# Prelude and attention joined into one program part, with the value weights folded inside the first tiles

## The chip, the cores and the metric

The kernel runs on one core of a Trainium2 chip. The metric is the device time of one execution in microseconds (us); lower is better. The engines work side by side, each through its own instruction stream in order: TensorE (PE, matrix products into PSUM), VectorE (DVE), ScalarE (ACT), GpSimd (POOL) and SyncE (SP, which here issues every DMA). They meet only at semaphores.

## What is computed

```python
x = x + xattn(layernorm(x), ctx_768, Wq, Wkv, Wproj, bproj)    # x: 32 x 64 x 256, ctx: 32 x 1601 x 192
x = x + attn(layernorm(x), ...)      # a selective state-space layer
x = x + ffn(layernorm(x), ...)       # eight mixed experts
# xattn: q = x @ Wq, (k, v) = y @ Wkv, 16 heads of 64
#        out = softmax(q k^T / 8) v, heads joined, @ Wproj + bproj
```

The change touches the first line alone, the cross attention of 64 rows against 1601 context rows in each of 32 batches.

## The kernel before

**Algebra.** Keys and values are never formed. The queries of a head go through the key weights (WkS), so scores are products of 192-long queries with the context itself. On the value side the probabilities gather context rows, and the value weights (WvS) are multiplied into the output weights (Wproj) once: Wvp, 24 blocks of 128 by 256, "the fold". Most products run as three float16 products of high and low halves, so almost each tensor is split into a rounded half and the rest.

**Prelude** (lines 162 to 237, a block of its own with its own semaphores). SP loads x, ident, the bias, WvS, Wproj, Wq and the key weights. VectorE takes LayerNorm statistics (L79), GpSimd the reciprocal root (L102), VectorE scales the 16 row blocks (L97), TensorE transposes them (L110), ScalarE keeps them (L116). VectorE adds the bias to X (L194). ScalarE and VectorE split the key weights (L231, L197). Then come the 24 fold products, each one over TensorE (L224), ScalarE (L236) and VectorE (L203), through two PSUM banks. A float32 product appears as two instructions. At the end of the block the engines meet.

**Attention block** (from line 322). A pair is two batches; each pair has 16 tiles G of 128 rows (two heads by 64 queries), 256 tiles in all. A batch's context comes in 8 pieces over 3 staging buffers (SP `load`, L334 to L343); GpSimd cuts each piece in two instructions into halves (`cut`, L372 to L384). Before the first tile the queries of pair 0 are made: two `q_half` (L401), copied (L501) and subtracted (L559), then eight `qk_group` (L411), copied (L508) and subtracted (L568), all through the one bank psM. The first `score` waits for all eight groups and for eight cut pieces.

**One tile.** TensorE: `score(G)` (L427, 20 products), then `turn_o(G-3)` (L449), `gather(G-2)` (L440, L441), then projection or queries of the next pair. VectorE: maximum (L576, L578), the high half `ph` of the exponentials (L585). ScalarE: the exponential (L517). GpSimd: the low half `pl` (L392), then a cut. SP: transposes ph and pl by DMA (L352, L354), then issues one context load. score(G+1) waits for the exponential of G; pl(G) must be done before the exponential of G+1. Each engine runs these in one written order:

```python
for G in range(NT):                       # SP
    if G >= 2:
        sp.wait_ge(summed, G - 1)
    sp.wait_ge(hi_kept, G + 1)
    sp.dma_start_transpose(hT[G % 2][:, :, :], ph[:, :]).then_inc(hi_turned, 16)
    sp.wait_ge(lo_kept, G + 1)
    sp.dma_start_transpose(lT[G % 2][:, :, :], pl[:, :]).then_inc(lo_turned, 16)
    if G + PIECES + 2 < B * PIECES:
        load(G + PIECES + 2)
```

Of the kernel before, what the change touches and what calls it, by code (L numbers as in the profile page):

```python
# [21 lines left out]
P = 128  # L22
# [129 lines left out]
def attention(nc, a, sem, tensor_in, psum, X, ident, nhalf, xT):  # L152
    with ExitStack() as ctx:
# [8 lines left out]
        with ExitStack() as cs:  # L162
            sbs = tensor_in(cs)
            WvS = sbs("WvS", [P, HP, 3, P])
            Wpr = sbs("Wpr", [P, HP, C])
            Wk32 = sbs("Wk32", [P, HP, 2, 2 * P])
            wk_hi = sem("wk_hi")
            bpr = sbs("bpr", [P, C])
            x_in, w_in = sem("x_in"), sem("w_in")
            half_set, wvp_hi, wvp_done, wvp_kept, bias_in, wrap = (  # L170
                sem("half_set"), sem("wvp_hi"), sem("wvp_done"), sem("wvp_kept"), sem("bias_in"), sem("wrap"))
            ln = LayerNorm(nc, cs, "ln1", X, ident, psum, xT, nhalf)
            block = cs.enter_context(nc.Block())

            @block.sync
            def _(sp):
                sp.dma_start(X[:, :, :], a["x"].rearrange("(n p) c -> p n c", p=P)).then_inc(x_in, 16)
                sp.dma_start(ident[:, :], a["ident"]).then_inc(x_in, 16)
                sp.dma_start(bpr[:, :], a["bproj"].partition_broadcast(P)).then_inc(bias_in, 16)
                sp.dma_start(WvS[:, :, :, :], a["WvS"]).then_inc(w_in, 16)  # L180
                sp.dma_start(Wpr[:, :, :], a["Wproj"].rearrange("(g p) n -> p g n", p=P)).then_inc(w_in, 16)
                sp.dma_start(Wq[:, :, :], a["Wq"].rearrange("(k p) n -> p k n", p=P)).then_inc(w_in, 16)
                sp.dma_start(Wk32[:, :, :, :], a["WkS"]).then_inc(w_in, 16)
                sp.wait_ge(w_in, 64)

            @block.vector
            def _(dve):
                dve.memset(nhalf[:, :], -0.5).then_inc(half_set, 1)
                dve.wait_ge(x_in, 32)
                ln.vector(dve)  # L190
                dve.wait_ge(bias_in, 16)
                dve.wait_ge(ln.normed, NPAIR)

                dve.tensor_tensor(X[:, :, :], X[:, :, :], bpr[:, :][:, None, :].to_broadcast([P, NPAIR, C]), ALU.add)  # L194
                dve.wait_ge(w_in, 64)
                dve.wait_ge(wk_hi, 1)
                dve.tensor_tensor(WkS[:, 1, :, :, :], Wk32[:, :, :, :], WkS[:, 0, :, :, :], ALU.subtract)  # L197
                for g in range(HP):
                    for s in range(3):
                        n = 3 * g + s  # L200
                        k = 2 * g + s if s < 2 else H + g
                        dve.wait_ge(wvp_hi, n + 1)
                        dve.tensor_tensor(Wvp[:, 1, k, :], bank(psum, 2 + n % 2, C), Wvp[:, 0, k, :],  # L203
                                          ALU.subtract).then_inc(wvp_kept, 1)

            @block.gpsimd
            def _(pool):
                pool.wait_ge(half_set, 1)
                ln.gpsimd(pool)
                pool.wait_ge(ln.kept, 1)  # L210

                pool.tensor_copy(xT[:, :, B * T:B * T + PAIR_TOK], xT[:, :, 0:PAIR_TOK]).then_inc(wrap, 1)

            @block.tensor
            def _(pe):
                pe.wait_ge(x_in, 32)
                ln.tensor(pe)
                pe.wait_ge(w_in, 64)
                for g in range(HP):
                    for s in range(3):  # L220
                        n = 3 * g + s
                        if n >= 2:
                            pe.wait_ge(wvp_kept, n - 1)
                        pe.matmul(bank(psum, 2 + n % 2, C), WvS[:, g, s, :], Wpr[:, g, :],  # L224
                                  start=True, stop=True).then_inc(wvp_done, 1)

            @block.scalar
            def _(act):
                ln.scalar(act)
                act.wait_ge(w_in, 64)  # L230
                act.activation(WkS[:, 0, :, :, :], Wk32[:, :, :, :], ACT.Copy).then_inc(wk_hi, 1)  # L231
                for g in range(HP):
                    for s in range(3):
                        n = 3 * g + s
                        act.wait_ge(wvp_done, n + 1)
                        act.activation(Wvp[:, 0, 2 * g + s if s < 2 else H + g, :], bank(psum, 2 + n % 2, C),  # L236
                                       ACT.Copy).then_inc(wvp_hi, 1)

# [29 lines left out]
        rden = sb("rden", [P, 4])  # L268
        psS = psum[:, 0:2048]
# [3 lines left out]
        psM = bank(psum, 7)  # L273

# [50 lines left out]
        def _(sp):  # L325
# [19 lines left out]
            for K in range(PIECES + 2):  # L345
                load(K)
            sp.wait_ge(pad_set, 2)
            for G in range(NT):
                if G >= 2:
# [4 lines that stand above are left out]
                sp.dma_start_transpose(lT[G % 2][:, :, :], pl[:, :]).then_inc(lo_turned, 16)  # L354
                if G + PIECES + 2 < B * PIECES:
                    load(G + PIECES + 2)

        @block.gpsimd
        def _(pool):
# [26 lines left out]
            for K in range(PIECES + 1):  # L386
                cut(K)
            for G in range(NT):
                pool.wait_ge(hi_kept, G + 1)
                if G:  # L390
                    pool.wait_ge(lo_turned, 16 * G)
                pool.tensor_tensor(pl[:, 0:J], prob[:, :], ph[:, 0:J], ALU.subtract).then_inc(lo_kept, 1)  # L392
                if G + PIECES + 1 < B * PIECES:
                    cut(G + PIECES + 1)

        @block.tensor
        def _(pe):
            def q_half(pair, half):
                for g in range(4):
                    for k in range(2):  # L400
                        ins = pe.matmul(psM[:, g * P:(g + 1) * P],  # L401
                                        Wq[:, k, (4 * half + g) * P:(4 * half + g + 1) * P],
                                        xT[:, k, pair * PAIR_TOK:(pair + 1) * PAIR_TOK],
                                        start=(k == 0), stop=(k == 1))
                ins.then_inc(q_done, 1)

            def qk_group(g):
                for c in range(2):
                    for h2 in range(2):
                        for n, (w, q) in enumerate([(0, 0), (0, 1), (1, 0)]):  # L410
                            ins = pe.matmul(psM[:, (2 * c + h2) * P:(2 * c + h2 + 1) * P],  # L411
# [40 lines left out]
            def project(p, tt):  # L452
                pe.wait_ge(o_kept, 16 * p + HP + tt + 1)
                if tt == 0 and p:
                    pe.wait_ge(x_added, p)
# [6 lines left out]
            q_half(0, 0)  # L462
            pe.wait_ge(q_kept, 1)
            q_half(0, 1)
            pe.wait_ge(q_kept, 2)
# [31 lines left out]
        def _(act):  # L497
            def q_copy(n):
                half = n % 2
                act.wait_ge(q_done, n + 1)  # L500
                act.activation(qT[:, 0, 4 * half:4 * half + 4, :], psM.rearrange("p (g t) -> p g t", g=4),  # L501
                               ACT.Copy).then_inc(q_hi, 1)

            def qk_high(n):
                p, g = divmod(n, HP)
                act.wait_ge(qk_done, n + 1)
                for c in range(2):
                    ins = act.activation(Q[p % 2][:, c, :, 2 * g * T:(2 * g + 2) * T].rearrange("p b (h t) -> p h b t", h=2),  # L508
                                         psM[:, 2 * c * P:(2 * c + 2) * P].rearrange("p (h b t) -> p h b t", h=2, b=2),
# [26 lines left out]
            q_copy(0)  # L536
            q_copy(1)
            for g in range(HP):
                qk_high(g)
            for G in range(NT + BEHIND + 1):  # L540
                p, t = divmod(G, 16)
                if G < NT:
# [5 lines left out]
                if t < 10 and p + 1 < NPAIR:  # L548
                    if t < 2:
                        q_copy(2 * p + 2 + t)  # L550
                    else:
                        qk_high(HP * (p + 1) + t - 2)

        @block.vector
        def _(dve):
            def q_low(n):
                half = n % 2
                dve.wait_ge(q_hi, n + 1)
                dve.tensor_tensor(qT[:, 1, 4 * half:4 * half + 4, :], psM.rearrange("p (g t) -> p g t", g=4),  # L559
                                  qT[:, 0, 4 * half:4 * half + 4, :], ALU.subtract).then_inc(q_kept, 1)  # L560

            def qk_low(n):
                p, g = divmod(n, HP)
                dve.wait_ge(qk_hi, n + 1)
                for c in range(2):
                    hi, lo = (Q[p % 2][:, s, :, 2 * g * T:(2 * g + 2) * T].rearrange("p b (h t) -> p h b t", h=2)
                              for s in (c, 2 + c))
                    ins = dve.tensor_tensor(lo, psM[:, 2 * c * P:(2 * c + 2) * P].rearrange("p (h b t) -> p h b t", h=2, b=2),  # L568
# [41 lines left out]

            dve.memset(ph[:, J:], 0.0).then_inc(pad_set, 1)
            dve.memset(pl[:, J:], 0.0).then_inc(pad_set, 1)
            q_low(0)
            q_low(1)
            for g in range(HP):
                qk_low(g)
            for G in range(NT + BEHIND + 3):
                p, t = divmod(G, 16)
                if G < NT:
                    maximum(G)  # L620
                    high(G)
# [5 lines left out]
                if t < 10 and p + 1 < NPAIR:  # L627
                    if t < 2:
                        q_low(2 * p + 2 + t)
                    else:  # L630
                        qk_low(HP * (p + 1) + t - 2)
                if t == 4 and p:
                    dve.wait_ge(projected, HP * p)
                    dve.tensor_tensor(X[:, p - 1, :], psP, X[:, p - 1, :], ALU.add).then_inc(x_added, 1)
# [946 lines left out]
```

## Time and profile before

| | |
|---|---|
| runs | 2924.23, 2925.8, 2928.66 us; median 2925.8 |
| profiled execution | 2926.03 us, of which span 2924.2 |
| prelude, 0 to 54.5 us | PE busy 22.26, DVE 30.57, ACT 18.12, POOL 3.50 |
| first queries, 54.5 to 85.3 | PE 15.16, DVE 7.69, ACT 6.46, POOL 20.28 |
| tiles 0 to 7, 85.3 to 144.2 | PE 56.99 of 58.9 |
| tiles 8 to the end of attention, 144.2 to 2108 | PE 1955.44 of 1963.8 |
| the rest, 2108 to 2924 | PE 611.90 of 816 |

A stretch in which one engine is busy nearly all the time is bound by it; where none is, the time lies in hand-overs or transfers. Times are from the span's start. The granted clock is TensorE's, 1.00 for full speed (2.4 GHz) and 0.50 for half.

### The profile page before, as it was taken

The numbers are of one execution on the slowest core, as the hardware profiler recorded it, in microseconds if no ns is written. First come the engines' busy times: TensorE is split into PE (matmuls) and PEld (weight loads), VectorE is DVE, ScalarE is ACT, GpSimd is POOL, SyncE is SP. The second block draws the span as 40 slices with busy tenths as digits, with TensorE's granted clock in tenths as the row PEclk, the third lists the DMA queues.
The fourth block names the chain that finished last, engine by engine and source line by source line (L and its number), as shares of the span: only waits on it lengthen the run. The fifth ranks groups of instructions, "written<-read, shape, count | busy, mean of one in ns | idle before, by whom it ended". The sixth has DMA issues, their size and how long they took to land. (4 is left out here: it accounts for less than half of the span.)

```text
span 2924.2 us, 60260 instructions
## 1 busy us (share of the span) xinstructions
PE 2661.8 (91%) x24068; PEld 1685.6 (58%) x24068; DVE 1813.2 (62%) x3623; ACT 1257.5 (43%) x2480; POOL 1792.1 (61%) x1466
## 2 busy tenths in 40 slices
PE   4899999999999999999999999999755587769998
PEld 2566666666666666666666666666522221446665
DVE  4566565666656666565665656566545599546665
ACT  3334333333433334343333434333336588246665
POOL 2676676767667676676767667676312488345553
PEclk8899999999999999999999999999978799889999
DMA  4676676767667676677767677676420000011211
GB/s 150 131 165 149 153 162 146 163 147 158 156 153 160 144 165 149 156 158 149 158 150 162 149 154 166 142 162 152 108 50 0 11 1 1 25 45 53 61 53 46
DMA packets 952966, 348.25 MB, mean 119 GB/s; under 512 B 877200, under 2 KB 922896, under 8 KB 952432
## 3 DMA queue, kind: packets, MB, share of 16 engines
q1 hardware_dynamic: 952688, 344.41, 51.5%
q8 instruction: 191, 3.13, 0.4%
q14 instruction: 87, 0.71, 0.1%
HBM read 122.02 MB, written 4.19 MB: 43 GB/s over the span
## 5 line engine op out<-in xcount | busy, mean ns | idle before, releaser
L392 POOL TENSOR_TENSOR pl<-prob,ph 128x1601 f16<-128x1601 f32 x256 | 826.9, 3230 | 617.2 <-DVE ph L585 506.6
L427 PE MATMUL psum<-yT,Q 128*128 128x512 f16 (+1 forms) x5120 | 912.8, 333 | 3.5 <-ACT prob L517 1.9
L517 ACT ACTIVATE prob<-psum,nb 128x1601 f32<-128x1601 f32 x256 | 408.7, 1596 | 1067.5 <-DVE nb L578 1013.8
L440 PE MATMUL psum<-yN,hT 128*128 128x384 f16 (+1 forms) x3328 | 836.5, 326 | 0.3 <-DMA lT<-pl 0.3
L441 PE MATMUL psum<-yN,lT 128*128 128x192 f16 (+1 forms) x3328 | 815.3, 246 | 0.0
L427 PEld LDWEIGHTS psum<-yT,Q 128*128 128x128 f16 x5120 | 441.6, 97 | 466.4 <-issue 3.7
L576 DVE TENSOR_REDUCE mx<-psum 128x1 f32<-128x1024 f32 (+1 forms) x512 | 507.2, 991 | 215.8 <-PE psum L427 213.2
L585 DVE CAST ph<-prob 128x1601 f16<-128x1601 f32 x256 | 264.8, 1034 | 452.8 <-ACT prob L517 452.8
L440 PEld LDWEIGHTS psum<-yN,hT 128*128 128x128 f16 (+1 forms) x3328 | 325.1, 98 | 199.7 <-issue 0.5
L441 PEld LDWEIGHTS psum<-yN,lT 128*128 128x128 f16 (+1 forms) x3328 | 325.8, 98 | 2.9
L1506 DVE COPY W<-psum 128x1024 f32<-128x1024 f32 x128 | 156.8, 1225 | 117.4 <-PE psum L1381 115.9
L384 POOL TENSOR_TENSOR yN<-stage,yN 128x768 f16<-128x768 f32 (+1 forms) x128 | 175.0, 1368 | 10.3
L1471 ACT ACTIVATE W<-psum 128x1024 f32<-128x1024 f32 x128 | 131.2, 1025 | 108.9 <-PE psum L1381 104.5
L1045 ACT ACTIVATE h<-hs,dec 128x512 f32<-128x512 f32 x256 | 166.6, 715 | 22.6 <-POOL hs L1070 21.3
L1014 DVE SCALAR_TENSOR_TENSOR h<-psum,Bb,h 128x512 f32<-128x512 f32 x256 | 173.7, 745 | 4.1 <-PE psum L1083 1.7
L1070 POOL TENSOR_SCALAR hs<-h 128x512 f32<-128x512 f32 x256 | 155.1, 615 | 30.1 <-DVE h L1014 23.3
L458 PE MATMUL psum<-Wvp,OT 128*128 128x256 f16 x1152 | 146.8, 272 | 0.4 <-DVE OT L608 0.4
L1350 POOL CAST whi<-xT 128x512 f16<-128x512 f32 x64 | 39.1, 611 | 159.7 <-ACT xT L1467 159.7
L523 ACT ACTIVATE Olo<-psum,rden 128x192 f32<-128x192 f32 x256 | 107.7, 421 | 58.0 <-PE psum L441 57.6
L1381 PE MATMUL psum<-Gbd,whi 32*128 32x256 f16 x2048 | 98.1, 276 | 31.5 <-DVE W L1506 30.1
L411 PE MATMUL psum<-qT,WkS 128*128 128x128 f16 x1536 | 111.1, 224 | 12.2 <-DVE Q L568 10.8
L458 PEld LDWEIGHTS psum<-Wvp,OT 128*128 128x128 f16 x1152 | 110.0, 97 | 20.0 <-DVE OT L608 0.7
(158 smaller groups left out, 3372.3 us busy)
## 6 DMA issues: line engine op xcount, KB each, us to landing
stage<-in_ctxN SPq DMA_DIRECT2D x96, 384.0 KB
wnat<-in_WF SPq DMA_DIRECT2D x32, 512.0 KB, 4.2
stage<-in_ctxT SPq DMA_DIRECT2D x32, 400.5 KB
stage<-in_ctxT SPq DMA_DIRECT2D x64, 200.2 KB
stage<-in_ctxT SPq DMA_DIRECT2D x32, 400.0 KB
stage<-in_ctxT SPq DMA_DIRECT2D x64, 200.0 KB
hT<-ph SPq DMA_TRANSPOSE x256, 3.4
lT<-pl SPq DMA_TRANSPOSE x256, 3.4
```

The source lines that it names most:

```text
L384: pool.tensor_tensor(N_[0:r, m:m + w, CTX:], v, N_[0:r, m:m + w, 0:CTX], ALU.subtract).then_inc(piece_cut, 1)
L392: pool.tensor_tensor(pl[:, 0:J], prob[:, :], ph[:, 0:J], ALU.subtract).then_inc(lo_kept, 1)
L427: ins = pe.matmul(psS[:, lo:hi], Q[p % 2][:, q, b, tt * P:(tt + 1) * P], yT[b][:, y, lo:hi], start=(n == 0), stop=(n == 4))
L440: pe.matmul(psO[:, 0:2 * CTX], hT[G % 2][0:k, n, :], yN[b][0:k, n, :], start=(n == 0), stop=False)
L441: ins = pe.matmul(psO[:, 0:CTX], lT[G % 2][0:k, n, :], yN[b][0:k, n, 0:CTX], start=False, stop=(n == JN - 1))
L458: ins = pe.matmul(psP, OT[:, o, k, :], Wvp[:, w, k, :], start=(tt == 0 and n == m == 0), stop=(tt == HP - 1 and n == m == 2))
L517: act.activation(prob[:, :], psS[:, 0:J], ACT.Exp, bias=nb[:, G % 2:G % 2 + 1], scale=SCALE, accum_out=den[:, G % 4:G % 4 + 1]).then_inc(e ...
L576: dve.tensor_reduce(mx[:, m + n:m + n + 1], psS[:, lo:hi], AX_X, ALU.max).then_inc(maxed, 1)
L585: dve.tensor_copy(ph[:, 0:J], prob[:, :]).then_inc(hi_kept, 1)
L1014: dve.scalar_tensor_tensor(h2[g][:, :], psU[g], Bb[:, g, t:t + 1], h1[g][:, :], ALU.mult, ALU.add).then_inc(h2_done, 1)
L1045: act.activation(h1[g][:, :], hs[g][(t + 1) % 2][:, :], ACT.Copy, scale=dec[:, g, t:t + 1]).then_inc(h1_done, 1)
L1506: dve.tensor_copy(mixed_out(st, 2 * v + 1), mixed_in(1)).then_inc(kept_odd, 1)
```

## The change

The prelude's block goes; its steps move into the attention's block.

- SP issues x and ident, then context pieces 0 to 2, the key weights, Wq, and pieces 3 to 9 (each of these waits for a cut), then the bias and the first fold's inputs. Its loads no longer wait for the prelude's end.
- GpSimd cuts piece 0, takes the reciprocal root, cuts pieces 1 to 8, and then adds the bias to X, which was VectorE's.
- The first queries go through four free banks in place of psM; ScalarE converts the key weights in two halves, VectorE subtracts them in eight parts.
- The fold has no large buffers any more. Tile G below 8 does group G: SP loads three strips behind the tile's context load, for the next tile; TensorE makes two products behind score and turn_o and a third behind gather; ScalarE copies the first two ahead of the exponential; VectorE subtracts. The first projection waits for the whole fold.
- The copy of the first columns to the end of xT (L212) is dropped; that room holds strips.
- x's scaled rows, the key weights and the bias lie in buffers of the attention that are not in use yet.

```diff
+            def load_fold(g):
+                if g:
+                    sp.wait_ge(wvp_done, 2 * g)
+                sp.dma_start(vstrip[0][:, 0:2 * P].rearrange("p (s n) -> p s n", s=2), a["WvS"][:, g, 0:2, :]).then_inc(fold_in, 16)
+                sp.dma_start(vstrip[1][:, 0:P], a["WvS"][:, g, 2, :]).then_inc(fold_in, 16)
+                sp.dma_start(Wpr[:, :], a["Wproj"][g * P:(g + 1) * P, :]).then_inc(fold_in, 16)
+
+            sp.dma_start(X[:, :, :], a["x"].rearrange("(n p) c -> p n c", p=P)).then_inc(x_in, 16)
+            sp.dma_start(ident[:, :], a["ident"]).then_inc(x_in, 16)
+            for K in range(RING):
                 load(K)
+            sp.dma_start(Wk32, a["WkS"].rearrange("p g h n -> p (g h n)")).then_inc(wk_in, 16)
+            sp.dma_start(Wq[:, :, :], a["Wq"].rearrange("(k p) n -> p k n", p=P)).then_inc(w_in, 16)
+            for K in range(RING, PIECES + 2):
+                load(K)
+            sp.dma_start(bpr, a["bproj"].partition_broadcast(P)).then_inc(bias_in, 16)
+            load_fold(0)
...
                 if G + PIECES + 2 < B * PIECES:
                     load(G + PIECES + 2)
+                if G + 1 < HP:
+                    load_fold(G + 1)
...
-            for K in range(PIECES + 1):
+            cut(0)
+            pool.wait_ge(half_set, 1)
+            ln.gpsimd(pool)
+            for K in range(1, PIECES + 1):
                 cut(K)
+            pool.wait_ge(bias_in, 16)
+            pool.wait_ge(ln.normed, NPAIR)
+            pool.tensor_tensor(X[:, :, :], X[:, :, :], bpr[:, None, :].to_broadcast([P, NPAIR, C]), ALU.add).then_inc(x_biased, 1)
...
+            def fold_pair(g):
+                pe.wait_ge(fold_in, 48 * (g + 1))
+                if g:
+                    pe.wait_ge(wvp_kept, 2 * g)
+                for s in range(2):
+                    ins = pe.matmul(psV[:, s * C:(s + 1) * C], vstrip[0][:, s * P:(s + 1) * P], Wpr[:, :], start=True, stop=True)
+                ins.then_inc(wvp_done, 1)
+
+            def fold_rest(g):
+                pe.wait_ge(wvp_kept, 2 * g + 1)
+                pe.matmul(psV[:, 0:C], vstrip[1][:, 0:P], Wpr[:, :], start=True, stop=True).then_inc(wvp_done, 1)
+
+            pe.wait_ge(x_in, 32)
+            ln.tensor(pe)
+            pe.wait_ge(ln.kept, 1)
+            pe.wait_ge(w_in, 16)
+            for half in range(2):
+                q_half(0, half, bank(psum, half))
             for g in range(HP):
-                if g:
-                    pe.wait_ge(qk_lo, g)
-                qk_group(g)
+                pe.wait_ge(wk_hi, g // 4 + 1)
+                pe.wait_ge(wk_lo, g + 1)
+                if g in (0, 3):
+                    pe.wait_ge(q_kept, g // 3 + 1)
+                if g >= 4:
+                    pe.wait_ge(qk_lo, g - 3)
+                qk_group(g, bank(psum, (2 + g) % 4))
...
                     turn_o(G - BEHIND - 1)
+                if G < HP:
+                    fold_pair(G)
                 if BEHIND <= G < NT + BEHIND:
                     gather(G - BEHIND)
+                if G < HP:
+                    fold_rest(G)
...
+            ln.scalar(act)
+            act.wait_ge(wk_in, 16)
+            for half in range(2):
+                w = slice(2048 * half, 2048 * half + 2048)
+                act.activation(wk_flat[:, 0, w], Wk32[:, w], ACT.Copy).then_inc(wk_hi, 1)
+                q_copy(half, bank(psum, half))
             for g in range(HP):
-                qk_high(g)
+                qk_high(g, bank(psum, (2 + g) % 4))
             for G in range(NT + BEHIND + 1):
                 p, t = divmod(G, 16)
+                if G < HP:
+                    fold_pair_high(G)
                 if G < NT:
                     exponentials(G)
...
+            ln.vector(dve)
+            for half in range(2):
+                wk_low(4 * half)
+                q_low(half, bank(psum, half))
+                for g in range(4 * half + 1, 4 * half + 4):
+                    wk_low(g)
             for g in range(HP):
-                qk_low(g)
+                qk_low(g, bank(psum, (2 + g) % 4))
             for G in range(NT + BEHIND + 3):
                 p, t = divmod(G, 16)
                 if G < NT:
                     maximum(G)
+                    if G < HP:
+                        fold_pair_low(G)
                     high(G)
                     reciprocal(G)
...
```

## Rows read from the trace of the kernel before

**Rows 1.** The page, busy tenths of TensorE in 40 slices.

```profile
PE   4899999999999999999999999999755587769998
```

**Rows 2.** Timeline to 78 us (start, duration, engine, line), and one DMA issue.

```profile
19.25 5.49 DVE L97 TENSOR_SCALAR ln_xn<-X,ln_mean,ln_rstd 128x256 f32<-128x256 f32 x16 [3.09 <-POOL ln_rstd L102]
25.29 1.03 PE L224 MATMUL psum<-Wpr,WvS 128*128 128x256 f32 x4
25.98 3.63 ACT L231 ACTIVATE WkS<-Wk 128x4096 f16<-128x4096 f32 x1
29.72 4.43 DVE L197 TENSOR_TENSOR WkS<-Wk,WkS 128x4096 f16<-128x4096 f32 x1 [0.44 <-ACT WkS L231]
54.90 2.02 PE L401 MATMUL psum<-xT,Wq 128*128 128x128 f32 x16 [1.20 <-PEq L162]
59.15 0.86 POOL L372 CAST yT<-stage 128x801 f16<-128x801 f32 x1 [36.82 <-DMA stage<-in_ctxT]
77.02 0.54 POOL L384 TENSOR_TENSOR yN<-stage,yN 65x192 f16<-65x192 f32 x1
...
Wk<-in_WkS SPq DMA_DIRECT2D x1, 2048.0 KB, 16.3
```

**Rows 3.** Timeline, last query-key group, first score, first exponential.

```profile
82.18 1.46 PE L411 MATMUL psum<-qT,WkS 128*128 128x128 f16 x12 [1.54 <-DVE Q L568]
83.68 0.66 ACT L508 ACTIVATE Q<-psum 128x256 f16<-128x256 f32 x2 [2.34 <-PE psum L411]
84.37 0.76 DVE L568 TENSOR_TENSOR Q<-psum,Q 128x256 f16<-128x256 f32 x2 [2.24 <-ACT Q L508]
85.27 4.88 PE L427 MATMUL psum<-yT,Q 128*128 128x512 f16 x20 [1.63 <-DVE Q L568]
91.23 1.60 ACT L517 ACTIVATE prob<-psum,nb 128x1601 f32<-128x1601 f32 x1 [6.90 <-DVE nb L578]
```

**Rows 4.** Timeline, VectorE and GpSimd at once: second LayerNorm, then L748.

```profile
2114.36 0.85 DVE L97 TENSOR_SCALAR ln_xn<-X,ln_mean,ln_rstd 128x256 f32<-128x256 f32 x1
2114.38 0.69 POOL L662 COPY xT<-xT 128x512 f32<-128x512 f32 x1 [2.64 <-ACT xT L116]
...
2206.92 6.02 DVE L748 TENSOR_TENSOR x<-xs,x 128x512 f16<-128x512 f32 x2 [4.58 <-ACT x L858]
```

**Rows 5.** Timeline of one tile, 118 to 129 us.

```profile
118.78 1.60 ACT L517 ACTIVATE prob<-psum,nb 128x1601 f32<-128x1601 f32 x1 [3.78 <-DVE nb L578]
120.49 1.00 DVE L585 CAST ph<-prob 128x1601 f16<-128x1601 f32 x1 [1.75 <-ACT prob L517]
121.60 3.23 POOL L392 TENSOR_TENSOR pl<-prob,ph 128x1601 f16<-128x1601 f32 x1 [1.02 <-DVE ph L585]
121.64 3.56 PE L427 MATMUL psum<-yT,Q 128*128 128x512 f16 x20
124.86 1.44 SPq L354 DMA_TRANSPOSE lT<-pl  x1
126.34 0.58 SPq L341 DMA_DIRECT2D stage<-in_ctxN  x1
128.48 0.83 PE L411 MATMUL psum<-qT,WkS 128*128 128x128 f16 x12
```

**Rows 6.** DMA issues (KB, us to landing), then half a microsecond's DMA share, GB/s.

```profile
out<-X SPq DMA_DIRECT2D x16, 128.0 KB, 2.3
lT<-pl SPq DMA_TRANSPOSE x256, 3.4
...
128.50:129.00 0.50, 0.50 (x12) 0.50 (x10) 0.50 (x3) 0.32 (x1) 0.00 (x0) 1.00 0.91 369
129.00:129.50 0.50, 0.50 (x8) 0.34 (x6) 0.49 (x4) 0.25 (x2) 0.42 (x1) 1.00 0.39 154
```

**Rows 7.** Timeline, the eighth exponential and the ninth score.

```profile
141.29 1.60 ACT L517 ACTIVATE prob<-psum,nb 128x1601 f32<-128x1601 f32 x1 [3.78 <-DVE nb L578]
144.16 3.56 PE L427 MATMUL psum<-yT,Q 128*128 128x512 f16 x20
```

**Rows 8.** Windows: busy PE, PEld, DVE, ACT, POOL; granted clock; DMA share, GB/s.

```profile
30.00:31.00 1.00, 0.00 (x0) 0.00 (x0) 1.00 (x1) 0.17 (x1) 0.00 (x0) 0.50 0.00 0
88.00:89.00 1.00, 1.00 (x6) 0.42 (x5) 0.05 (x1) 0.00 (x0) 0.00 (x0) 1.00 0.00 0
```

More of the change, by code:

```diff
@@ L159, in attention @@
         Wvp = sb("Wvp", [P, 2, 3 * HP, C], F16)
[L162 to L237, printed above, removed]
@@ L268, in attention @@
         rden = sb("rden", [P, 4])
+        Wpr = sb("Wpr", [P, C])
+        vstrip = [xT[:, k, B * T:] for k in range(2)]
+        Wk32 = Q[1][:, :, :, :].rearrange("p s b n -> p (s b n)").bitcast(F32)
+        bpr = yN[1][:, :, :].rearrange("p n c -> p (n c)")[:, 0:2 * C].bitcast(F32)
+        xn = Q[0][:, :, :, :].rearrange("p s b n -> p (s b n)").bitcast(F32).rearrange("p (n c) -> p n c", c=C)
+        ln = LayerNorm(nc, ctx, "ln1", X, ident, psum, xT, nhalf, xn)
+        x_in, w_in, wk_in, bias_in = sem("x_in"), sem("w_in"), sem("wk_in"), sem("bias_in")
+        half_set, wk_hi, wk_lo, x_biased = sem("half_set"), sem("wk_hi"), sem("wk_lo"), sem("x_biased")
+        fold_in, wvp_done, wvp_hi, wvp_kept = sem("fold_in"), sem("wvp_done"), sem("wvp_hi"), sem("wvp_kept")
         psS = psum[:, 0:2048]
@@ L273, in attention @@
         psM = bank(psum, 7)
+        psV = bank(psum, 4)
+        wk_flat = WkS[:, :, :, :, :].rearrange("p w g h n -> p w (g h n)")
         loaded = [sem(f"loaded{i}") for i in range(RING)]
@@ L397, in _, with q_half @@
         def _(pe):
-            def q_half(pair, half):
+            def q_half(pair, half, ps=psM):
                 for g in range(4):
                     for k in range(2):
-                        ins = pe.matmul(psM[:, g * P:(g + 1) * P],
+                        ins = pe.matmul(ps[:, g * P:(g + 1) * P],
                                         Wq[:, k, (4 * half + g) * P:(4 * half + g + 1) * P],
@@ L405, in q_half, with qk_group @@
                 ins.then_inc(q_done, 1)
-            def qk_group(g):
+            def qk_group(g, ps=psM):
                 for c in range(2):
@@ L410, in qk_group @@
                         for n, (w, q) in enumerate([(0, 0), (0, 1), (1, 0)]):
[L411 removed]
+                            ins = pe.matmul(ps[:, (2 * c + h2) * P:(2 * c + h2 + 1) * P],
                                             WkS[:, w, g, h2, c * P:(c + 1) * P], qT[:, q, g, :],
@@ L453, in project @@
                 pe.wait_ge(o_kept, 16 * p + HP + tt + 1)
-                if tt == 0 and p:
-                    pe.wait_ge(x_added, p)
+                if tt == 0:
+                    if p:
+                        pe.wait_ge(x_added, p)
+                    else:
+                        pe.wait_ge(wvp_kept, 2 * HP)
                 for n, k in enumerate((2 * tt, 2 * tt + 1, H + tt)):
@@ L497, in _, with q_copy, qk_high @@
         def _(act):
-            def q_copy(n):
+            def q_copy(n, ps=psM):
                 half = n % 2
                 act.wait_ge(q_done, n + 1)
-                act.activation(qT[:, 0, 4 * half:4 * half + 4, :], psM.rearrange("p (g t) -> p g t", g=4),
+                act.activation(qT[:, 0, 4 * half:4 * half + 4, :], ps.rearrange("p (g t) -> p g t", g=4),
                                ACT.Copy).then_inc(q_hi, 1)
-            def qk_high(n):
+            def qk_high(n, ps=psM):
                 p, g = divmod(n, HP)
@@ L534, in o_copy, with fold_pair_high, fold_rest_high @@
                 act.activation(OT[C1:P, 0, H + tt, tok], psT[C1:P, P + T:2 * P], ACT.Copy).then_inc(o_hi, 1)
-            q_copy(0)
-            q_copy(1)
+            def fold_pair_high(g):
+                act.wait_ge(wvp_done, 2 * g + 1)
+                act.activation(Wvp[:, 0, 2 * g:2 * g + 2, :], psV.rearrange("p (k c) -> p k c", c=C), ACT.Copy).then_inc(wvp_hi, 1)
+            def fold_rest_high(g):
+                act.wait_ge(wvp_done, 2 * g + 2)
+                act.activation(Wvp[:, 0, H + g, :], psV[:, 0:C], ACT.Copy).then_inc(wvp_hi, 1)
+            ln.scalar(act)
[4 more added lines that the diff above has]
+                q_copy(half, bank(psum, half))
             for g in range(HP):
-                qk_high(g)
+                qk_high(g, bank(psum, (2 + g) % 4))
             for G in range(NT + BEHIND + 1):
                 p, t = divmod(G, 16)
+                if G < HP:
+                    fold_pair_high(G)
                 if G < NT:
@@ L552, in _, with q_low, qk_low @@
                         qk_high(HP * (p + 1) + t - 2)
+                if G < HP:
+                    fold_rest_high(G)
         @block.vector
         def _(dve):
-            def q_low(n):
+            def q_low(n, ps=psM):
                 half = n % 2
                 dve.wait_ge(q_hi, n + 1)
-                dve.tensor_tensor(qT[:, 1, 4 * half:4 * half + 4, :], psM.rearrange("p (g t) -> p g t", g=4),
+                dve.tensor_tensor(qT[:, 1, 4 * half:4 * half + 4, :], ps.rearrange("p (g t) -> p g t", g=4),
                                   qT[:, 0, 4 * half:4 * half + 4, :], ALU.subtract).then_inc(q_kept, 1)
-            def qk_low(n):
+            def qk_low(n, ps=psM):
                 p, g = divmod(n, HP)
@@ L609, in o_low, with fold_pair_low, fold_rest_low, wk_low @@
                                   ALU.subtract).then_inc(o_kept, 1)
+            def fold_pair_low(g):
+                dve.wait_ge(wvp_hi, 2 * g + 1)
+                dve.tensor_tensor(Wvp[:, 1, 2 * g:2 * g + 2, :], psV.rearrange("p (k c) -> p k c", c=C),
+                                  Wvp[:, 0, 2 * g:2 * g + 2, :], ALU.subtract).then_inc(wvp_kept, 1)
+            def fold_rest_low(g):
+                dve.wait_ge(wvp_hi, 2 * g + 2)
+                dve.tensor_tensor(Wvp[:, 1, H + g, :], psV[:, 0:C], Wvp[:, 0, H + g, :], ALU.subtract).then_inc(wvp_kept, 1)
+            def wk_low(g):
+                w = slice(512 * g, 512 * g + 512)
+                dve.wait_ge(wk_hi, g // 4 + 1)
+                dve.tensor_tensor(wk_flat[:, 1, w], Wk32[:, w], wk_flat[:, 0, w], ALU.subtract).then_inc(wk_lo, 1)
+            dve.memset(nhalf[:, :], -0.5).then_inc(half_set, 1)
             dve.memset(ph[:, J:], 0.0).then_inc(pad_set, 1)
             dve.memset(pl[:, J:], 0.0).then_inc(pad_set, 1)
-            q_low(0)
-            q_low(1)
+            dve.wait_ge(x_in, 32)
+            ln.vector(dve)
[4 more added lines that the diff above has]
+                    wk_low(g)
             for g in range(HP):
-                qk_low(g)
+                qk_low(g, bank(psum, (2 + g) % 4))
             for G in range(NT + BEHIND + 3):
@@ L620, in _ @@
                     maximum(G)
+                    if G < HP:
+                        fold_pair_low(G)
                     high(G)
@@ L631, in _ @@
                         qk_low(HP * (p + 1) + t - 2)
+                if G < HP:
+                    fold_rest_low(G)
                 if t == 4 and p:
                     dve.wait_ge(projected, HP * p)
+                    if p == 1:
+                        dve.wait_ge(x_biased, 1)
                     dve.tensor_tensor(X[:, p - 1, :], psP, X[:, p - 1, :], ALU.add).then_inc(x_added, 1)
```

10 lines of the change are left out of this document (3 added, 7 removed).

## The prediction

> **What bounds the kernel now.** I read the busy slices of the page first [rows 1]: TensorE is 90% or more busy from the third of 40 slices until the attention ends, so a tile of the steady part can gain nothing. The two slices of 73 us ahead of that hold the prelude and the first eight tiles; only there has the change something to win, and only there can it lose. So I read the timeline of that stretch in order [rows 2, 3]. LayerNorm's scaled rows end at 24.7 us. Then ScalarE and VectorE split the key weights, and 24 value products of 256 columns go one by one from TensorE over ScalarE to VectorE; the first query product starts at 54.9. The first context piece is cut on GpSimd at 59.15, the eighth at 77.6, and eight query-key groups follow each other at 3.0 us through one bank. The first score starts at 85.27. Call this time S0. The ninth tile's score starts at 144.16 [rows 7]; from there on both kernels run the same work, bound by TensorE, so the difference of the two kernels is how far this one start moves.
>
> **Part 1: up to the first score.** Context loads and cuts now run behind x. The transfers ahead of the key and query weights shrink (both landed by 24.7 before [rows 2], 8.41 plus 16.3), so loads are not what is late. Eight pieces took GpSimd 18.4 us (59.15 to 77.6); piece 0 fits ahead of its reciprocal root, and pieces 1 to 7 fill it from 19.25 on, then piece 8. That puts 16 GpSimd instructions beside the 16 instructions of L97, which ran free at 0.34 us each.
>
> Here is the first hidden price. In the second LayerNorm one L97 ran into a GpSimd copy: it took 0.85 us and ended 0.14 us after the copy ended [rows 4]. I take it that each L97 waits for the GpSimd instruction that is running, and that the next GpSimd instruction gets in ahead of the next L97. Then one L97 passes for each GpSimd instruction, and the rows end at 19.25 + 18.5 + 16 x 0.14 = 40.0 instead of 24.7. Ends: 24.7 if they pass freely, 41 if each costs 0.2.
>
> From there, with durations of [rows 2, 3]: last transposes 0.55 later; two query products of 2.02 each at full clock, about twice that at half. TensorE was nearly idle before, so I take the first at half and the second at full, 6 us, to 46.7: the first score began at half clock as well and had full clock back at 88, after under 3 us [rows 3, 8]. ScalarE converts half of the key weights (3.63 / 2), copies a half of the queries (0.66), and repeats: to 47.8. VectorE subtracts that second half of queries (0.76, to 48.5) and has three of its eight 512-column weight subtractions left, 4.43 / 8 = 0.55 alone. They run beside the bias addition, now on GpSimd. What two subtractions with two SBUF inputs cost each other is bounded by L748: two of 2048 columns took VectorE 6.02 beside GpSimd [rows 4], against 4.43 for as many columns alone [rows 2], 1.36 times. That makes 2.3 us, to 50.8. Then eight query-key subtractions: 0.74 each if VectorE bounds them (50.8 + 5.9 = 56.7); at half clock the last four groups go at TensorE's 1.46 and end at 59.0. Four banks replace one, so 3.0 us a group becomes 0.74 to 1.46. I take S0 = 58.5, between 42 (L97 passes freely) and 64 (below). Piece 7 is cut by about 37 and is not late. Gain: 85.3 - 58.5 = 26.8 us.
>
> The bias addition (4096 columns; GpSimd needs 3.23 for 1601 [rows 5], so 8.3) waits for a load that SP issues only after piece 6 is cut, about 37. It runs from about 41 to 50, and the first low half is wanted at 68: hidden, with 18 us to spare. The bank and half-split edits cost nothing further.
>
> **Part 2: the folds in tiles 0 to 7.** I count from the start e of a tile's exponential. Rows 5 are one tile: ph starts at e + 1.71, pl on GpSimd at e + 2.82, its DMA transpose is issued at e + 6.08 and the next context load at e + 7.56, ending 0.58 later. SP issues the three strips of the NEXT tile's fold behind these. At 0.5 us apiece the third starts at about e + 9.2. With 2.3 us to landing, as for 128 KB of the output [rows 6], it would be there at e + 11.5. The transpose (3.4 to landing) and the load are ahead in the same queue, though: data of that load still flows to about 129.4, e + 10.6 [rows 6]; 320 KB at the 369 GB/s of that stretch add 0.9, and some 0.3 for completion. I take e + 11.85 (ends 11.3 and 13).
>
> TensorE is through with the last tile's gather, strip and groups at about e + 3.9 and with the next tile's score at e + 7.5, and stands before fold_pair until then; the gather of two tiles back is queued behind it. ScalarE stands before fold_pair_high, and the next exponential is queued behind it. Two products of 256 columns take 1.03 (four instructions [rows 2]), then a ScalarE copy of 512 columns 0.6, with 0.1 of handing over: the next exponential starts at e + 13.6. Before, the period was 7.51 (scores at 121.64 and, three tiles on, 144.16 [rows 5, 7]). So a wait for a transfer takes the place of TensorE as the bound. Nothing hides it: the chain exponential, ph, pl, SP, strips, fold, exponential is closed. TensorE's own work in it is about 9.0 (7.5 plus 768 columns at 2 ns), which leaves it idle for over 4 us a tile.
>
> That idle stretch can drop the clock. TensorE stopped at 26.3 [rows 2] and had fallen to half, 1.2 GHz, by 30 [rows 8]; the fold's products then cost 1.03 more, a period of 14.6. I take 13.9 for the mean. Seven periods and 0.6 for two loads in two parts: 97.9 us from the first exponential to the eighth.
>
> The first one comes 5.96 after S0 before [rows 3]; with the first fold between, about 6.7. After the eighth, gather (3.2), the last strip (0.5) and a query-key group still run after a fold that ended 0.6 ahead of it: the ninth score starts 3.9 after it (2.87 before [rows 7]). Sum: 6.7 + 97.9 + 3.9 = 108.5 against 144.16 - 85.27 = 58.9, so +49.6.
>
> **Total.** 49.6 - 26.8 = +22.8 us. The profiled run took 2926.03 (span 2924.2), the median of the runs is 2925.8: 2948.8, say 2949.
>
> **The rivals.**
> A, the forecast: 2949, by itself 2941 to 2957, 0.47.
> B, the bias addition holds all eight weight subtractions: they start only at 50.1, take 4.6 and two query subtractions 1.5, then 8.2 for the groups: S0 = 64, so 2955. For it: the copy held L97 to its end [rows 4]. Against it: L748 lost 1.6 us beside a GpSimd instruction of about 4. 0.14.
> By the Trainium skill, "SBUF — State Buffer", section "Who interferes with whom", a VectorE instruction with two SBUF inputs and a GpSimd instruction that reads SBUF exclude each other for a whole instruction; by that rule B holds. The trace agrees for L97 (0.85 us beside the copy) and is undecided for L748.
> C, the clock is at half in every tile: period 14.7 and a slower gather at the end, 7 x 0.8 + 2 = +7.6, so 2956. 0.14.
> The Trainium skill, "TensorE: Matmul & The Clock Gate", section on HAM oscillation, tells of a loop that waits for a DMA in each tile and starts each tile cold; by that rule C holds. The trace shows such a fall (30 us), not whether 4 us are enough each time.
> E, GpSimd's cuts do not hold L97: the rows end at 24.7 and S0 is 43: 2949 - 15.5 = 2933.5, and 2928 if the strips land at e + 11.3 with the clock full. For it: the one case in the trace is a copy, and the cuts are casts and subtractions; against it: they read SBUF as the copy does [rows 4]. 0.15.
> D, the other side: the strips are there in time and the tiles stay bound by TensorE. It decides where the strips land before the score's end, about e + 7.5, instead of at e + 11.85. Then a tile costs 9.0, seven of them 34 us less, 2949 - 34 = 2915. Against it: SP can't issue them before pl is done at e + 6.05, and the code has them behind two other transfers. For it only that the queue order or a wait may be other than I read it. 0.10.
>
> **How the numbers follow.** The predicted time is A's. The range takes in B, C and E: from 2930 (E with its later strips, most of it) to 2963 (B and C together, 2961, and a landing a little later). Less than 2 in 10 is outside, D and the low end of E. A measurement of this kernel tells about 0.2%, 5.9 us, from no change: faster is below 2920, D alone, 0.10; same is E's low end and a little of A's misfits, 0.09; the rest, 0.81, is slower.
>
> **What would show it.** Steps 1: L97's instructions end at about 40 and lie one to a GpSimd instruction; the first score at 58 to 59. Step 2: in tiles 1 to 7 the exponential waits behind the fold's copy, TensorE waits for a DMA into the strip tiles for 4 us or more in each, and exponentials stand 13.6 to 14.6 apart; granted clock below 1 there. From the ninth tile on nothing differs. A period near 9 us would make the prediction wrong at its root; L97 ending near 25 would take off 15 us; a strip landing other than 2.3 to 3.8 us after its issue moves the sum by seven times the difference.

## The result, and the profile after

The changed kernel takes 2950.15 us (median of 4 runs, 2949.91 to 2951.6), beside 2925.58 before: a ratio of 1.0084, with a 95% interval of 1.0072 to 1.0097. It is slower by 24.6 us; 2949 was forecast. The profiled execution took 2949.99 with a span of 2948.2, 24.0 more than before.

| | before | after | forecast |
|---|---|---|---|
| first score (S0) | 85.27 | 58.73 | 58.5 |
| first score to ninth score | 58.89 | 112.72 | 108.5 |
| ninth score to the end | 2780.0 | 2776.8 | as before |

So 26.5 us are won ahead of the tiles, 53.8 are lost in tiles 0 to 7, and 3.3 come back after them.

The page of the changed kernel, busy tenths of TensorE and granted clock in 40 slices; only the first two slices differ from before in kind [rows 1], the later ones by a tenth at most:

```profile
PE   4799999999999999999999999999855587669998
...
PEclk9899999999999999999999999999978799879999
```

The timeline ahead of the first score (start, duration, engine, line), answering [rows 2, 3]:

```profile
19.07 19.17 DVE L97 TENSOR_SCALAR Q<-X,ln_mean,ln_rstd 128x256 f32<-128x256 f32 x16 [3.10 <-POOL ln_rstd L102]
...
38.46 8.86 POOL L347 TENSOR_TENSOR X<-X,yN 128x4096 f32<-128x4096 f32 x1 [0.69 <-DMA yN<-in_bproj]
39.20 4.90 PE L361 MATMUL psum<-xT,Wq 128*128 128x128 f32 x32
...
41.87 6.01 DVE L625 TENSOR_TENSOR WkS<-Q,WkS 128x512 f16<-128x512 f32 x1 [3.63 <-ACT WkS L534]
...
53.21 5.38 DVE L570 TENSOR_TENSOR Q<-psum,Q 128x256 f16<-128x256 f32 x16
...
58.73 3.56 PE L387 MATMUL psum<-yT,Q 128*128 128x512 f16 x20 [1.80 <-DVE Q L570]
```

The 16 scaled rows (L97) take 19.17 us in place of 5.49 [rows 2]. The first key-weight subtraction, 0.6 us of work, takes 6.01: it ends 0.56 us after the bias addition on GpSimd (38.46 + 8.86 = 47.32). Single L97 instructions and the GpSimd instruction each of them ran beside:

```profile
24.00 0.91 POOL L330 CAST yT<-stage 128x800 f16<-128x800 f32 x1
24.12 0.93 DVE L97 TENSOR_SCALAR Q<-X,ln_mean,ln_rstd 128x256 f32<-128x256 f32 x1
24.97 1.75 DVE L97 TENSOR_SCALAR Q<-X,ln_mean,ln_rstd 128x256 f32<-128x256 f32 x1
24.98 1.59 POOL L332 TENSOR_TENSOR yT<-stage,yT 64x800 f16<-64x800 f32 x1
```

One L97 to a GpSimd instruction, each ending 0.14 to 0.15 us after it, as in the copy of [rows 4].

One tile, answering [rows 5]. Its exponential starts at 123.95 (e), the next at 138.23:

```profile
123.95 1.59 ACT L503 ACTIVATE prob<-psum,nb 128x1601 f32<-128x1601 f32 x1
125.66 1.00 DVE L587 CAST ph<-prob 128x1601 f16<-128x1601 f32 x1 [0.89 <-ACT prob L503]
126.73 3.23 POOL L352 TENSOR_TENSOR pl<-prob,ph 128x1601 f16<-128x1601 f32 x1 [9.07 <-DVE ph L587]
129.99 1.59 SPq L306 DMA_TRANSPOSE lT<-pl  x1
131.63 0.58 SPq L278 DMA_DIRECT2D stage<-in_ctxN  x1
132.25 0.45 SPq L285 DMA_DIRECT2D xT<-in_WvS  x1
132.75 0.43 SPq L286 DMA_DIRECT2D xT<-in_WvS  x1
133.22 0.43 SPq L287 DMA_DIRECT2D Wpr<-in_Wproj  x1
136.39 1.31 PE L430 MATMUL psum<-Wpr,xT 128*128 128x256 f32 x4 [3.21 <-DMA Wpr<-in_Wproj]
137.74 0.60 ACT L524 ACTIVATE Wvp<-psum 128x512 f16<-128x512 f32 x1 [7.23 <-PE psum L430]
138.23 1.59 ACT L503 ACTIVATE prob<-psum,nb 128x1601 f32<-128x1601 f32 x1
```

Each step waits for the one above it. The waits of 55 to 170 us name the same link, the strips that the fold waits for (engine, line, who is waited for: total, times, longest); it is 3.8 us a tile in the mean:

```profile
PE psum L430 <- DMA Wpr<-in_Wproj: 26.9, 7, 6.1
```

The last strip, as a DMA issue of 60 to 170 us (KB, us to landing):

```profile
Wpr<-in_Wproj SPq DMA_DIRECT2D x7, 128.0 KB, 3.0
```

The windows (busy PE, PEld, DVE, ACT, POOL; granted clock; DMA share, GB/s) show the clock falling at the end of an idle stretch and coming back under work:

```profile
119.00:120.00 1.00, 0.00 (x0) 0.00 (x0) 0.00 (x0) 0.00 (x0) 0.00 (x0) 1.00 0.94 345
120.00:121.00 1.00, 0.00 (x0) 0.00 (x0) 0.00 (x0) 0.00 (x0) 0.00 (x0) 0.57 0.61 192
126.00:127.00 1.00, 1.00 (x6) 0.64 (x5) 1.00 (x4) 0.11 (x1) 0.27 (x1) 0.51 0.00 0
127.00:128.00 1.00, 1.00 (x11) 0.74 (x10) 0.26 (x2) 0.00 (x0) 1.00 (x1) 1.00 0.00 0
```

The eight exponentials start at 63.76, 79.24, 94.25, 109.17, 123.95, 138.23, 151.57 and 167.09: 14.76 apart in the mean. In all seven periods the clock falls to half, for about 3 to 10 us at a stretch. The last of them and the ninth score, answering [rows 7]:

```profile
167.09 1.59 ACT L503 ACTIVATE prob<-psum,nb 128x1601 f32<-128x1601 f32 x1
...
171.45 3.56 PE L387 MATMUL psum<-yT,Q 128*128 128x512 f16 x20
```

### The profile page after: what moved, and what is told of

Same layout as the page of the kernel before. It is cut to its first block and busy times, and to the rows that moved or that the text cites. A ratio compares the mean times of both kernels' runs of the same rounds, so it can differ in the third digit from the quotient of the medians.

```text
span 2948.2 us, 60278 instructions
## 1 busy us (share of the span) xinstructions
PE 2669.3 (91%) x24068; PEld 1694.6 (57%) x24068; DVE 1823.2 (62%) x3621; ACT 1254.9 (43%) x2473; POOL 1800.6 (61%) x1466
## 3 DMA queue, kind: packets, MB, share of 16 engines
q1 hardware_dynamic: 954960, 344.41, 50.8%
## 5 line engine op out<-in xcount | busy, mean ns | idle before, releaser
L598 DVE SCALAR_TENSOR_TENSOR On<-psum,rden,Olo 128x192 f32<-128x192 f32 x256 | 106.8, 417 | 20.3 <-ACT Olo L509 12.3
```

## The experiments

All start from the changed kernel. The theory: in tiles 1 to 7 the transfer of the strips is the bound, with the clock's fall on top; ahead of the first score GpSimd holds VectorE. The kernel before was run beside them again, 2926.94 in the first group of four and 2926.57 in the second of three. The changed kernel was not; "less" is always against its 2950.15. As the kernel before came out 1.4 and 1.0 us above its 2925.58 there, a gain may be larger by about that much, and a difference of 2 us says little.

**No transfers in the tiles.**

```diff
-                pe.wait_ge(fold_in, 48 * (g + 1))
+                pe.wait_ge(fold_in, 48)
...
-                if G + 1 < HP:
-                    load_fold(G + 1)
```

> Edit: the strips are loaded once, for group 0, and every tile's fold uses them; the fold's products, copies, subtractions and waits on other engines stay (so the value weights of all groups are those of group 0: the transfers of groups 1 to 7 are left out). Theory T (the transfer of the next strips is the bound of tiles 1 to 7): exponentials come back from 14.8 us apart to about 9.0, TensorE's own work, the clock stays at 1.0 in these tiles, and the time falls by 7 x 5.8 = 40 us, to about 2910. Rival W (it is the added work, 24 products and their hand-overs between three engines, whatever the transfer does): the exponentials stay over 12 us apart and the time stays within 10 us of 2950.

This kernel leaves out the transfers of groups 1 to 7. Measured 2905.46 us, 44.7 less than the changed kernel and 0.9929 of the kernel before (0.9912 to 0.9945). From the timeline, ScalarE:

```profile
89.18 1.59 ACT L501 ACTIVATE prob<-psum,nb 128x1601 f32<-128x1601 f32 x1
...
98.01 1.59 ACT L501 ACTIVATE prob<-psum,nb 128x1601 f32<-128x1601 f32 x1
...
106.83 1.59 ACT L501 ACTIVATE prob<-psum,nb 128x1601 f32<-128x1601 f32 x1
```

The exponentials stand 8.83 apart, 8.66 in the mean of the seven. All 24 products, copies, subtractions and their waits are still there. The granted clock is 1.00 in all these tiles. So the loss is the transfer and what follows from it, the clock's fall among it; the added work alone costs a full tile 1.3 us (8.83 against 7.51). Theory T holds, rival W falls.

**Strips issued between the transposes.**

```diff
                 sp.dma_start_transpose(hT[G % 2][:, :, :], ph[:, :]).then_inc(hi_turned, 16)
+                if G + 1 < HP:
+                    load_fold(G + 1)
                 sp.wait_ge(lo_kept, G + 1)
                 sp.dma_start_transpose(lT[G % 2][:, :, :], pl[:, :]).then_inc(lo_turned, 16)
                 if G + PIECES + 2 < B * PIECES:
                     load(G + PIECES + 2)
-                if G + 1 < HP:
-                    load_fold(G + 1)
```

> Edit: SP issues the next tile's strips between the two DMA transposes, before it waits for pl, and not behind the context load. Theory T: the strips are issued at about e + 4.5 (e: start of the tile's exponential) and are there by e + 8.3, the next exponential at e + 10.1: 7 x 4.7 = 33 us less, about 2917, faster than the kernel before. Rival Q (queue: strips wait behind the transposes' data whatever their place, and the low transpose is then late): the period stays over 13 and the time above 2940.

Measured 2914.09 us, 36.1 less, and 0.9961 of the kernel before (0.9946 to 0.9975). Its timeline in one tile:

```profile
102.53 1.59 ACT L503 ACTIVATE prob<-psum,nb 128x1601 f32<-128x1601 f32 x1
...
107.92 0.43 SPq L287 DMA_DIRECT2D Wpr<-in_Wproj  x1
...
108.58 1.61 SPq L308 DMA_TRANSPOSE lT<-pl  x1
...
110.48 1.13 PE L430 MATMUL psum<-Wpr,xT 128*128 128x256 f32 x4 [0.51 <-DMA Wpr<-in_Wproj]
112.14 1.59 ACT L503 ACTIVATE prob<-psum,nb 128x1601 f32<-128x1601 f32 x1
```

The fold starts at e + 7.95 in place of e + 12.44, and the wait of TensorE for it is down to 0.51. The low transpose is issued at e + 6.05, no later than before. The seven periods are 9.28 to 10.36, and the clock falls in one of them, so that the 36.1 hold the clock's part too. Moving three issues past one wait of SP turns the change from a loss into a gain; rival Q falls.

**Clock held up.**

```diff
                 if g:
                     pe.wait_ge(wvp_kept, 2 * g)
+                    for _ in range(26 if g == 1 else 14):
+                        pe.matmul(psV, Q[0][:, 0, 0, 0:P], yT[0][:, 0, 0:512], start=True, stop=True)
+                pe.wait_ge(fold_in, 48 * (g + 1))
```

(The wait for the strips moves behind the filling products.)

> Edit: TensorE makes 14 float16 products of 512 columns (26 in tile 1) into the fold's bank while it would wait for the strips; the fold overwrites them, the result is the same. Theory C (the idle stretch drops the clock, and the fold's products and the last gather pay for it): the clock stays at 1.00 in tiles 1 to 7, fold pairs take 1.1 in place of 1.15 to 2.07, period 13.6 to 13.9, the time falls by 5 to 8 us to about 2943. Rival N (the period is set by the transfer alone, the clock is a sign only): within 2 us of 2950.

Measured 2947.85 us (2945.54 to 2949.68), 2.3 less, between the two expectations; the time alone does not decide between them, the periods do. In its timeline:

```profile
120.55 1.13 PE L432 MATMUL psum<-Wpr,xT 128*128 128x256 f32 x4 [1.79 <-DMA Wpr<-in_Wproj]
121.72 0.60 ACT L526 ACTIVATE Wvp<-psum 128x512 f16<-128x512 f32 x1 [8.66 <-PE psum L432]
122.21 1.59 ACT L505 ACTIVATE prob<-psum,nb 128x1601 f32<-128x1601 f32 x1
...
136.10 1.59 ACT L505 ACTIVATE prob<-psum,nb 128x1601 f32<-128x1601 f32 x1
```

The clock stayed up in five of the seven periods: 14.60 (the load in two parts), 13.94, 13.91, 13.89 and 13.10 (the small load), 13.9 in the mean. The same five tiles of the changed kernel took 15.48, 14.92, 14.78, 14.28 and 13.34, 14.56 in the mean. In the other two it fell all the same, for about 4 us each, one of them the last; there the ninth score came 5.3 us after the exponential. The whole stretch from first to ninth score is 109.7 in place of 112.7 us. So the clock's share of the loss is 3 us as far as this edit removed it; in those five tiles 13.9 is the period that the transfer sets by itself, and the clock adds 0.7 us a tile to it.

**Bias addition after the key weights.**

```diff
             pool.wait_ge(ln.normed, NPAIR)
+            pool.wait_ge(wk_lo, HP)
```

> Edit: the bias addition on GpSimd also waits until VectorE has subtracted all eight parts of the key weights. Theory L (two instructions with two SBUF inputs exclude each other, so the first key-weight subtraction waited 5.4 us for the 8.9 us addition): that subtraction takes 0.6 in place of 6.0, the first score comes at 53.5 in place of 58.7, and the time falls by 5 us to 2945. Rival M (that subtraction was late for another reason, as L748 pointed to a mild slowing only): it stays at several us, and the first score moves by less than 1.5 us.

Measured 2947.16 us (2942.49 to 2948.7), 3.0 less. In its timeline:

```profile
41.84 0.69 DVE L626 TENSOR_TENSOR WkS<-Q,WkS 128x512 f16<-128x512 f32 x1 [3.64 <-ACT WkS L535]
...
48.44 8.85 POOL L348 TENSOR_TENSOR X<-X,yN 128x4096 f32<-128x4096 f32 x1 [10.70 <-DVE WkS L626]
53.72 3.56 PE L388 MATMUL psum<-yT,Q 128*128 128x512 f16 x20 [1.80 <-DVE Q L571]
```

The same subtraction at the same time takes 0.69 in place of 6.01, and the first score comes 5.0 sooner. Theory L holds. In the tiles 0.6 of it is given back in the profile (113.36 from first to ninth score). The other 1.4 is no more than the shift of the kernel before in this group, and the runs lie 6 us apart.

**Cuts after the scaled rows.**

```diff
             ln.gpsimd(pool)
+            pool.wait_ge(ln.normed, NPAIR)
             for K in range(1, PIECES + 1):
                 cut(K)
```

> Edit: GpSimd waits until all 16 scaled rows are done before it cuts piece 1. Theory L (each L97 waited for a GpSimd instruction that was running): L97's instructions are 0.32 apart again and end at 24.6 in place of 38.2; pieces 1 to 7 are cut by 41 and their 16 instructions then hold the key-weight subtractions, one to an instruction, to about 38.5; the first score comes at 46 in place of 58.7, time 2950 - 12.7 = about 2937. Rival P (the pieces are the bound: holding the cuts back makes them late): the first score comes at 52 or later, the gain is under 7 us.

Measured 2938.72 us, 11.4 less. In its timeline:

```profile
19.27 5.26 DVE L97 TENSOR_SCALAR Q<-X,ln_mean,ln_rstd 128x256 f32<-128x256 f32 x16 [3.10 <-POOL ln_rstd L102]
...
28.00 1.59 POOL L332 TENSOR_TENSOR yT<-stage,yT 64x801 f16<-64x801 f32 x1
...
29.54 1.31 POOL L330 CAST yT<-stage 128x800 f16<-128x800 f32 x1
30.93 1.93 POOL L332 TENSOR_TENSOR yT<-stage,yT 64x800 f16<-64x800 f32 x1
...
47.62 8.85 POOL L348 TENSOR_TENSOR X<-X,yN 128x4096 f32<-128x4096 f32 x1 [1.46 <-DMA yN<-in_bproj]
...
48.64 3.56 PE L388 MATMUL psum<-yT,Q 128*128 128x512 f16 x20 [1.63 <-DVE Q L571]
```

The rows take 5.26 again. The first score comes at 48.64, 10.1 sooner, not at 46: the key-weight subtractions now run beside cuts, one to an instruction, to 41.2 in place of 38.5, because GpSimd pays as well. Its casts go from 0.85 to 1.3 and its subtractions from 1.59 to 1.93 where they take turns with VectorE. Each of the eight key-weight subtractions ends 0.53 to 0.56 us after a GpSimd instruction ends, as the one beside the bias addition did; GpSimd loses 0.3 to 0.5 us to each.

**All three edits.** The strips between the transposes, the late bias addition and the cuts after the rows.

```diff
             ln.gpsimd(pool)
+            pool.wait_ge(ln.normed, NPAIR)
             for K in range(1, PIECES + 1):
...
             pool.wait_ge(ln.normed, NPAIR)
+            pool.wait_ge(wk_lo, HP)
...
+                if G + 1 < HP:
+                    load_fold(G + 1)
                 sp.wait_ge(lo_kept, G + 1)
...
-                if G + 1 < HP:
-                    load_fold(G + 1)
```

> Edit: the cuts of x5, the late bias addition of x4 and the strips between the transposes of x2, together. If the two places (before the first score, tiles 1 to 7) add up and the bias addition is out of the way already in x5: x2's 2914 less 12.7 = about 2901, 1 per cent faster than the kernel before. If what is won ahead of the first score is given back in the tiles (pieces or strips late), it stays at 2910 or above.

Measured 2903.33 us (2902.54 to 2904.17), 46.8 less than the changed kernel and 0.9921 of the kernel before (0.9904 to 0.9937). The gains of the two places add up: 36.1 (the strips) and 11.4 (the cuts, which keep the bias addition off the key weights too) make 47.5. The first score is at 48.42 and the ninth at 126.47, 17.7 us sooner than before the change.

**Strips ahead of the context load, behind both transposes.**

```diff
                 sp.dma_start_transpose(lT[G % 2][:, :, :], pl[:, :]).then_inc(lo_turned, 16)
+                if G + 1 < HP:
+                    load_fold(G + 1)
                 if G + PIECES + 2 < B * PIECES:
                     load(G + PIECES + 2)
-                if G + 1 < HP:
-                    load_fold(G + 1)
```

> Edit: SP issues the next tile's strips ahead of the context load, both still behind the low transpose. If the strips' time is the issue of four DMAs in a row and the load's data ahead of them in the queue, they land 0.6 to 1.2 us sooner and seven tiles gain 4 to 9 us, to about 2943. If the low transpose's own data are what they wait for, less than 2 us.

Measured 2940.31 us, 9.8 less. The profiled execution is the longest of the four, 2944.34, and its first score came at 60.72, 2.0 later than in the changed kernel; what follows is read from its tiles alone. The DMA view of 60 to 170 us:

```profile
Wpr<-in_Wproj SPq DMA_DIRECT2D x7, 128.0 KB, 2.4
```

The last strip's issue is one place earlier and its landing takes 2.4 in place of 3.0 us. The fold starts at e + 11.35 in the mean of the seven tiles, where it was e + 12.48, and the mean period falls from 14.76 to 13.55. So the load ahead in the queue is worth about 1.2 us a tile: 0.6 of issue and 0.6 of data. Most of the other 5 us of the period above 8.66 lie in the strips' being behind pl and its transpose at all, as the 9.65 of the run with the strips between the transposes shows; a part is the clock, which still fell four times in the seven periods.

## Why the prediction was right

The mechanism held in both parts: GpSimd holds VectorE ahead of the first score, and the strips' transfer closes a chain in the tiles. That the sum landed within 1.2 us of the median is luck in part. What rivals B and C say of the hardware held too, and for both together the prediction had 2961; the terms that came out too small there were made up for by terms priced too high, and by 3.3 us that nothing had forecast.

**L97 held by GpSimd, one to an instruction: right.** The rows ended at 38.24, forecast 40.0. The edit that keeps GpSimd away gives them 5.26 again.

**The key weights beside the bias addition: mis-sized, by a misread row.** I took a factor of 1.36 from L748 and had all eight subtractions done at 50.8. The first one alone waited for the whole addition, and they ended at 53.28. That is rival B's mechanism, and delaying the addition brings the first score 5.0 us sooner. The factor rests on a row that I misread: L748's two instructions are of 512 columns each [rows 4], 1,024 in all, and not as many as the 4,096 of L197. So neither the 1.36 nor the loss of 1.6 us, which I held against B, can be read from it. The trace of before has the four instructions of that row one by one:

```profile
2206.92 2.43 DVE L748 TENSOR_TENSOR x<-xs,x 128x512 f16<-128x512 f32 x1 [4.58 <-ACT x L858]
2206.96 4.22 POOL L748 TENSOR_TENSOR x<-xs,x 128x512 f16<-128x512 f32 x1 [26.59 <-ACT x L858]
2208.96 3.98 DVE L748 TENSOR_TENSOR x<-xs,x 128x512 f16<-128x512 f32 x1
2210.79 3.96 POOL L748 TENSOR_TENSOR x<-xs,x 128x512 f16<-128x512 f32 x1
```

They end at 2209.35, 2211.18, 2212.94 and 2214.75, VectorE and GpSimd by turns, 1.76 to 1.83 apart. Two engines that take turns would look like this, so the row spoke for B and not against it. That is argued from the rows: what one such instruction takes by itself no run shows. S0 came out right because the neighbours were overpriced: the rows ended 1.8 early, the two query products took 4.90 in place of 6, and the eight query-key subtractions ran at full clock, 5.38, where I had taken the 8.2 of half clock.

By the Trainium skill, "SBUF — State Buffer", section "Who interferes with whom", a VectorE instruction with two SBUF inputs contends with a GpSimd instruction that reads SBUF, and the shared port pair is an exclusive lock; the runs agree, with 6.01 against 0.69 us for one subtraction, and with both engines slowed in the run that put the cuts beside the key weights. L97 is not such an instruction: it has one large input and two scalars per row. The prediction counted it as agreement with that rule all the same; what holds it is shown by the runs alone, 19.17 against 5.26 us.

**First score to first exponential: 5.03, forecast 6.7.** The score ran at full clock, 3.56 in place of 4.88.

**The closed chain of a tile: right in every link, one size off.** In the tile shown, ph at e + 1.71, pl at e + 2.78, its transpose at e + 6.04, the load at e + 7.68, the last strip at e + 9.27: all within 0.15. The strips' landing was the mis-sized one: the fold started at e + 12.44, and at e + 12.48 in the mean of the seven tiles, forecast 11.85 and at most 13. So the period at full clock is 13.9 and not 13.6. TensorE was to stand idle for 4 us or more in each tile; it did so in two of seven, 2.73 to 6.11 us, because it reached the fold later than forecast, in the tile shown at e + 9.2 and not at e + 7.5, with its gather at half clock. The strips do not need the link they are in, as the run with the strips between the transposes shows.

**The clock: rival C, not the third of it that I had put in.** It fell in all seven tiles: the mean period was 14.76 against C's 14.7, seven of them 103.3 against 97.9. That C's figure is met so closely is luck as well: C has 1.0 us a tile for the clock and nothing for a later landing, and the runs show 0.7 for the clock, in five tiles, and 0.3 for the landing. The whole stretch of the tiles was 112.7 against 108.5.

**After the ninth score: nothing was forecast, 3.3 us came back.** From the ninth score to the second LayerNorm, which follows attention, every kernel here takes the same, 1958.2 to 1958.6. The two stages behind, parted where the third LayerNorm starts, take 442.3 and 379.4 us in the profile of before, 440.0 and 378.5 in that of after, and 438.6 to 441.4 and 376.6 to 378.2 in the seven others. The profile of before is the longest of the nine. No edit here touches those stages; what sets this spread was not tried and stays open. Without it the sum, 22.8, would have been 4.5 us short of the 27.3 that the profile shows at the ninth score.

**The other rivals.** E, that cuts don't hold L97, is excluded by the timeline. D's price, 34 us for strips that are there in time, was near: moving the issues won 36.1, and taking the transfers away altogether 44.7, with a full tile at 8.83 where the prediction had 9.0 for TensorE's own work.

## What to carry to other kernels

Count where in a queue's written order the issue of a transfer stands: an issue behind a wait on this step's result can't serve the next step in time, and one whose order doesn't need that wait belongs ahead of it. When work is moved beside other work, add up which instructions of VectorE and GpSimd will then take turns, and let the long or the unneeded one (here the bias addition, and cuts with slack) wait until the critical one is through. Dissolving a prelude of 54 us into the loop is worth what the chain ahead of the first score gets shorter, and only if each tile's extra step is hidden; here the same steps gave 24.6 us of loss or 23 of gain by the place of a few lines. And before a price is scaled from another row, compare the sizes that the two rows print: the one factor here that rested on a misread size was the one with the wrong mechanism.

## What was not expected of the hardware

A VectorE subtraction of 512 columns with both inputs in SBUF took 0.69 us by itself and 6.01 beside a GpSimd addition of 8.86, ending 0.56 after it, while the query-key subtractions, with one input in PSUM, ran beside that addition (in the run with the late bias) at 0.67 us for a group's two, as fast as in the changed kernel without it. And GpSimd does not always come off free: cuts took 1.3 and 1.93 in place of 0.85 and 1.59 us when VectorE's subtractions came between them, yet L97's instructions beside the same cuts cost it only 0.00 to 0.07 each.
